# Inverse deviation of twelve layer norms: Ln and Exp on ScalarE in place of an addition and a power on GpSimd

### What does this kernel compute?

```python
x = x + layernorm(attention(layernorm(x)))   # 16 heads of width 8, causal
x = x + layernorm(ffn(layernorm(x)))         # ternary weights, 128 -> 512 -> 128, relu

# attention: heads 0..5  softmax(q k^T / sqrt(8)) v
#            heads 6..9  softmax(1 / (1e-6 + dis)) v,
#                        dis = sqrt(1/curv) * arccosh(max(-curv * inner, 1 + 1e-7))
#            heads 10..15 softmax on normalised q, k
# then y @ proj_w.T + proj_b

def layernorm(x, eps=1e-5):
    return (x - mean(x)) / sqrt(var(x) + eps)
```

### Which lines change?

The twelve inverse deviations of the stages proj, c_mid and f2 move from GpSimd's queue to ScalarE's. There they are Ln of the variance with eps as the bias, then Exp with scale -0.5, each a tile of 128 partitions by one to four elements. They are issued at the start of the same stage of the list, now of ScalarE's. The two norms ahead of attention (a_stats) stay on GpSimd.

```diff
@@ scalar
+            def inverse_deviation(x, m):
+                nb = LN_BLOCKS[x][1]
+                e.wait_ge(ln_aggr[x], nb * (m + 1))
+                nc.scalar.activation(vare[x][:, :], mv[x][:, :, 1], ACT.Ln, bias=epsln[:, 0:1]).then_inc(ln_vare[x], 1)
+                e.wait_ge(ln_vare[x], m + 1)
+                nc.scalar.activation(rstd[x][:, :], vare[x][:, :], ACT.Exp, scale=-0.5).then_inc(ln_rstd[x], 1)
...
             def stage(u):
                 what = u[0]
+                if what in ("proj", "c_mid", "f2"):
+                    inverse_deviation(f"c{u[1]}", ("proj", "c_mid", "f2").index(what))
@@ gpsimd
                 if what == "a_stats":
                     inverse_deviation(f"a{u[1]}", 0)
-                if what in ("proj", "c_mid", "f2"):
-                    inverse_deviation(f"c{u[1]}", ("proj", "c_mid", "f2").index(what))
```

### What does the profiler show before the change?

How to read it: one execution, slowest core, us unless ns; L and a number is a source line. 1 busy time by engine, 2 the same in 40 slices (tenths; PEclk the granted TensorE clock), 3 DMA queues, 4 the chain that set the end, 5 groups by cost and what they waited for, 6 DMA issues and landing times.

```text
span 257.7 us, 3629 instructions; the slowest of 8 cores (252.3 to 257.7 us)
## 1 busy us (share of the span) xinstructions
PE 184.4 (72%) x1114; PEld 79.7 (31%) x1114; DVE 190.5 (74%) x431; ACT 181.0 (70%) x190; POOL 153.3 (59%) x137
## 2 busy tenths in 40 slices
PE   0284340878869897988878587987876879984972
PEld 0131230331333343222434113221333223742662
DVE  2758861788986648889898989878897676437755
ACT  8522740262879857898899899789885799993241
POOL 9852639636338299239496573944492559775512
PEclk9999855575595569999999855899997999999599
DMA  5217547555400000000000000000000000000002
GB/s 118 73 35 76 88 117 218 175 151 153 135 1 2 3 0 4 0 0 3 1 1 3 0 0 1 3 1 0 3 1 1 3 0 0 3 0 0 1 3 81
DMA packets 6356, 9.39 MB, mean 36 GB/s; under 512 B 886, under 2 KB 5342, under 8 KB 5762
## 3 DMA queue, kind: packets, MB, share of 16 engines
q1 hardware_dynamic: 6338, 9.16, 14.5%
HBM read 6.82 MB, written 2.24 MB: 35 GB/s over the span
## 4 chain that ended last, share of the span: by engine, by line
PE 39%; DVE 29%; ACT 8%; DMA 8%; issue 6%; POOL 5%; SPq 4%; POOLq 0%; DVEq 0%; ACTq 0%
PE psO L643 10%; DVE mx L1047 9%; PE psS L631 7%; PE psM L690 6%; DMA KA<-k_parts 4%; PE psM L618 3%; PE psM L746 3%; ACT Pt L798 3%; DVE Rt L974 3%; PE psM L737 3%; DVE Ut L967 2%; DMA x<-x 2%; DVE early L967 2%; PE psM L671 2%; PE psM L663 2%
## 5 line engine op out<-in xcount | busy, mean ns | idle before, releaser
L798 ACT ACTIVATE Pt<-psS 128x1024 f32<-128x1024 f32 (+2 forms) x60 | 53.9, 938 | 29.0 <-PE psS L634 19.7
L1047 DVE TENSOR_REDUCE mx<-psM 128x1 f32<-128x512 f32 (+3 forms) x96 | 59.2, 652 | 10.1 <-PE psM L690 5.8
L690 PE MATMUL psM<-KA,QA 128*128 128x512 bf16 (+3 forms) x120 | 40.5, 371 | 13.4 <-DVE mx L1047 7.5
L471 POOL TENSOR_TENSOR Rt<-Rt,mB 128x2048 f32<-128x2048 f32 (+3 forms) x11 | 39.0, 3546 | 18.3 <-ACT Rt L819 9.5
L631 PE MATMUL psS<-QA,KA 128*128 128x512 bf16 (+3 forms) x144 | 40.3, 367 | 1.6 <-ACT Pt L798 1.5
L460 POOL TENSOR_TENSOR Rt<-Rt,early 128x2048 f32<-128x2048 f32 (+1 forms) x5 | 20.6, 4129 | 27.4 <-ACT Rt L807 27.3
L464 POOL TENSOR_SCALAR Rt<-Rt,rcv 128x512 f32<-128x512 f32 (+3 forms) x40 | 27.4, 686 | 15.1 <-ACT Rt L811 12.4
L643 PE MATMUL psO<-Pt,V 128*32 128x512 f32 (+3 forms) x288 | 33.2, 560 | 0.9 <-ACT Pt L798 0.9
L663 PE MATMUL psM<-QA,KA 128*128 128x512 bf16 (+3 forms) x48 | 16.5, 399 | 13.4 <-issue 7.6
L690 PEld LDWEIGHTS psM<-KA,QA 128*128 128x128 bf16 x120 | 12.0, 103 | 43.3 <-DVE mx L1047 28.1
L631 PEld LDWEIGHTS psS<-QA,KA 128*128 128x128 bf16 x144 | 14.3, 107 | 21.7 <-issue 12.1
(11 more groups left out here) (147 smaller groups left out, 336.3 us busy)
## 6 DMA issues: line engine op xcount, KB each, us to landing
QA<-q_parts SPq DMA_DIRECT2D x12, 192.0 KB
KA<-k_parts SPq DMA_DIRECT2D x12, 192.0 KB
q_parts<-sp SPq DMA_DIRECT2D x2, 384.0 KB, 5.3
k_parts<-sp SPq DMA_DIRECT2D x2, 384.0 KB, 5.6
x<-x SPq DMA_DIRECT2D x2, 256.0 KB, 4.4
w_sb<-w SPq DMA_DIRECT2D x2, 256.0 KB, 3.2
Rt<-consts SPq DMA_DIRECT2D x1, 384.0 KB, 5.9
out<-x SPq DMA_DIRECT2D x1, 256.0 KB, 2.4
```

Of the source, the lines that this page charges most:

```text
L471: engine.tensor_tensor(tile(k), tile(k), mB[:, :, t0 - HALF * c:t0 - HALF * c + w], ALU.subtract).then_inc(sub_done[place("shift", k)], 1)
L690: last = nc.tensor.matmul(o, queries(s, P * tb, P), KA[:, kh, s, 0:kn], start=True, stop=not diag, skip_group_check=True)
L798: nc.scalar.activation(Pt[:, n % PR, hr[0]:hr[1], 0:w], scores_of(i, hr[1] - hr[0], w), ACT.Exp).then_inc(s_free[i % 2], 1)
L1047: nc.vector.tensor_reduce(mx[:, kh, i0:i0 + ns, tb], misc(u)[:, 0:ns * kn].rearrange("p (s k) -> p s k", s=ns), AX.X, ALU.max).then_inc(fr ...
```

### How long did it take before?

| | before |
|---|---|
| median time of 3 runs | 259.84 us (259.01 to 261.25) |
| profiled execution | 259.53 us |
| its span, slowest core | 257.7 us (eight cores: 252.3 to 257.7) |
| busy PE / DVE / ACT / POOL | 72% / 74% / 70% / 59% |
| chain that ended last, by engine | PE 39%, DVE 29%, ACT 8%, DMA 8%, POOL 5% |
| add of eps on GpSimd (L1223), twelve | mean 206 ns, 2.5 us in all |
| power on GpSimd (L1225), twelve | 539 / 656 / 1087 ns (min / median / max) |
| a Ln of 128x16 on ScalarE (L891) | 216 ns |
| statistics of the second piece at f2 (L946), start and length | 249.07 us, 0.25 us |

### What did the forecast say?

No engine binds the last 60 us alone; a chain of waits passes between ScalarE, TensorE, VectorE and GpSimd. Terms 1.6 + 0.6 + 2.7 + 1.9 - 0.4 = 6.4 us, a little absorbed by slack, gave 265.5 us, range 261.5 to 269.5.

### What happened to the run time?

Run time went up by 4.7%.

| | before | after |
|---|---|---|
| median time of 4 runs each | 259.42 us (256.78 to 261.25) | 270.69 us (270.19 to 271.43) |
| ratio | | 1.047, 95% interval 1.041 to 1.053 |
| profiled execution | 259.53 us | 271.43 us |
| its spans, eight cores | 252.3 to 257.7 us | 260.1 to 269.6 us |

The kernel became 11.3 us slower by the medians, and the range of the prediction (261.5 to 269.5) ends short of it. The ratio leaves out executions in a slower state (one die over 1% longer at a lower granted clock, or the run over 1.5% above the fastest of its kernel), so it is not the quotient of the two medians.

A forecast was written before the change was run, and what follows sets the result against it.

The forecast's parts named there:

- First projection and second norm: Piece 0 on ScalarE: the first pair delays the next softmax Exp by 1.6 us, the second norm's adds 0.6 us.
- First f2: Piece 0's f2 pair stands ahead of a weight Exp: ScalarE loses 3.7 us, the hyperbolic passes behind move about 2.7.
- Projections and middle norms of the last pieces: In the tail, the pairs of these stages on ScalarE were claimed to cost some 0.7 us.
- Copies behind the second f2: In the tail, the second f2's pair holds up copies of the last pieces' transposes: nearly 1 us, with the follower 1.2.
- Last norm: Only the last of the twelve pairs is plainly on the chain; moving it to ScalarE gains about 0.4 us.
- Slack between the engines should absorb a little: Over the last 60 us, slack between engines takes a little off the 6.4 us sum, giving 265.5 us expected.
- The way to the other side: ScalarE's stalls only eat idle time and freed GpSimd starts hyperbolic passes earlier: about 258.5 us; faster by over 1%, chance 0.05.
- The pair as a whole: Each added ScalarE Ln and Exp takes about 0.22 us, the pair some 0.5 us with the hand-over.

### Why was the prediction right about the way and wrong about the size?

The main cause of the slowdown is that ScalarE, which issues in order, stands still at each Ln until VectorE has the variance, while work that others need stands behind it. Two measurements show it. With the same twelve pairs on ScalarE, seven of them issued a few stages later, the kernel took 258.45 us against 258.38 before the change (ratio 0.998, interval 0.995 to 1.002). With GpSimd computing as before and ScalarE only waiting for the twelve variances at the change's places, it took 265.9 us (ratio 1.024, interval 1.014 to 1.034).

The prediction named this mechanism and forecast 265.5 us from 259.84; measured were 270.69 from 259.42. The step that failed is the size of its sum: 6.4 us of delays, less 0.7 for slack, stand against 12.1 us by which the last stretch of the work (from just ahead of the first projection to the end) grew on the core that sets the time (11.3 us by the medians). Several terms were too small, and TensorE's clock had none. The terms follow against the lag on a core whose TensorE kept most of its clock (core 2). The lag is by how much later than before the change a variance starts, counted from one VectorE instruction just ahead of the first projection. At the end it is 9.1 us there.

- First projection and second norm, forecast 1.6 + 0.6 = 2.2 us: measured 2.8. The step looked only at ScalarE's queue. VectorE also works in order, and in it a pass of the hyperbolic heads that waits for ScalarE's delayed logarithm (3.78 us idle ahead of it) stands in front of the first norm's application. So the second variance came 2.2 us later by itself, where 1.6 was forecast, and the pair's 0.5 us was added to that.
- First f2, forecast 2.7 us: measured 2.6 (the lag grows from 2.8 to 5.4 us). ScalarE waited 3.09 us ahead of the pair, and part of it was taken back by GpSimd, as forecast.
- Projections and middle norms of the last pieces, forecast 0.7 us: measured 1.7 (the lag grows from 5.4 to 7.1 us). The projection of the third piece held up the copies of the fourth and the second, and the second norms of the third and fourth then held up the relus of the second; the prediction had put all of these into one lump and read it from no row.
- Copies behind the second f2, forecast 1.2 us: measured 1.5, and 0.9 more (the lag grows from 7.1 to 9.5) as the last product of the feed-forward layer took 3.13 us at a granted clock of 0.63 instead of 2.19 at 1.00.
- Last norm, forecast 0.4 us gained: measured 0.4. From the end of the last variance to its application it was 1.01 us before (254.15 to 255.16) and 0.60 after (266.47 to 267.07).
- "Slack between the engines should absorb a little", 0.7 us taken off the sum of 6.4: no row shows anything absorbed beyond what GpSimd took back at the first f2. From variance to variance the lag on that core only grows, 2.2, 2.8, 5.4, 6.5, 7.1 and 9.5 us, up to the gain of the last norm.
- TensorE's clock had no term. Within one execution the same program took 75.8 us for the last stretch on core 2 and 78.8 on core 0. At one of the products that part them, sixteen matmuls, core 0's granted clock was 0.57 (mostly 1.2 GHz) after 2.04 us of idle time, and they took 3.49 us; core 2's was 1.00 (2.4 GHz) after 2.05, and they took 2.02. The metric takes the slowest core, and of the 12.1 us by which core 0 lags, some 3 are the clock's by this comparison, beside the 0.9 that core 2 lost too. No run held the clock up while the queue stood still, so this share is a reading of the traces, not an experiment, and why a core stays at the lower level stays open.

So the 12.1 us on the slowest core exceed the forecast 5.7 by 6.4: 3.9 are the clock's by this reading, 1.0 the last pieces', 0.7 the slack, 0.6 the first two norms', 0.3 the copies', less 0.1 at the first f2.

The way to the other side that the prediction named, stalls that only eat idle time, did not come to pass: GpSimd, though freed, waited for ScalarE's logarithms and exponentials instead (up to 7.7 and 8.6 us, against 0.8 and 2.5 before the change).

The pair as a whole was sized rightly, 0.5 us; the Ln alone took 0.28 to 0.30 us where 0.22 was forecast from a Ln of 128x16, the Exp 0.20, and the Exp began 0.03 us after the Ln's end. The Trainium skill, "ScalarE: Activation LUTs", section "Table sets: the hidden batching unit", puts ln and exp into one table set, so that no load stands between them; the trace agrees, with that gap of 0.03 us. The Trainium skill, on the same page, section "What ACT_TABLE_LOAD costs", gives about 280 ns for a small ACTIVATE with its bias read from a tile and 186 ns with immediates; the trace agrees for the Ln, which has such a bias, with 279 to 298 ns, and comes near it for the Exp, with 203.

### What carries over to other kernels?

On an engine that issues in order, a small instruction costs what its wait holds up, not its duration: twelve pairs of 0.5 us each cost 11.3 us at one place, and no measurable time with seven of them a few stages later. Before moving such work to a busier queue, compare for each instance the time its operand is ready with the start of the next instruction of that queue, and follow the wait into the other in-order queues that it feeds. Issue it behind whatever can run while the operand is made, and add no credit for slack that no row shows.

### What did the runs show of the hardware that was not expected?

- With the change the cores drew apart: the last stretch took 66.4 to 66.8 us on the eight cores before, and 75.8 to 78.9 after. The sixteen matmuls of one product took 2.02 us on every core before, and 2.02 to 3.65 after. With the first piece's norms alone on ScalarE they took 3.54 to 3.75 us on three cores after the same 1.08 us of idle time as before the change, and 2.02 on the other five, so the gap just ahead of them does not decide the level alone.
- A power on GpSimd grows with the few elements per partition: 0.54 to 0.61 us for 128x1, 0.70 for 128x2, 1.01 to 1.09 for 128x4, where ScalarE's Ln stays between 0.28 and 0.30.
